# Linear terms regrouped, squares and copies on ScalarE, six GpSimd sums a step, full tanh and low part 32 columns wide

**Profiler page.** One profiled execution on the slowest core, in us unless ns is written; L12 is line 12 of the kernel. 1 busy time (PEld: TensorE's weight loads), 2 busy tenths in 40 slices (PEclk: granted clock), 3 DMA queues, 4 the chain that ended last, 5 costly groups with the idle time before them and its releaser, 6 DMA issues.

```text
span 1718.8 us, 98239 instructions
## 1 busy us (share of the span) xinstructions
PE 1532.6 (89%) x36904; PEld 1233.0 (72%) x36904; DVE 1487.3 (87%) x8828; ACT 1046.6 (61%) x7466; POOL 1052.9 (61%) x4105
## 2 busy tenths in 40 slices
PE   0046777899999999999999999999999999999998
PEld 0015666677887877778877787778787777788776
DVE  6988888789988999899989999899989998999942
ACT  2206666566666666666666666666666666666631
POOL 0545666566666666666666666666666666666610
PEclk9995555699999999999999999999999999999999
DMA  8200000000000000000000000000000000000000
GB/s 321 110 0 3 4 4 4 3 4 4 4 4 28 4 4 4 4 29 4 4 4 29 4 4 4 28 4 4 4 4 29 4 4 4 28 5 4 4 26 13
DMA packets 9200, 32.66 MB, mean 19 GB/s; under 512 B 658, under 2 KB 914, under 8 KB 7571
## 3 DMA queue, kind: packets, MB, share of 16 engines
q1 hardware_dynamic: 8722, 26.39, 4.1%
HBM read 22.20 MB, written 4.19 MB: 15 GB/s over the span
## 4 chain that ended last, share of the span: by engine, by line
PE 77%; DVE 3%; issue 1%; ACT 1%; DVEq 0%; POOL 0%; POOLq 0%
PE rec L437 46%; PE ps_up L512 10%; PE ps_y L533 9%; PE ps_gate L512 9%; DVE r L742 1%; PE ps_had L478 1%; PE ps_up L478 1%; ACT t_parts L342 0%; DVE y_sb L784 0%; DVE q_sq L684 0%; DVE t_parts L650 0%; ACT xh_hi L389 0%; DVE hid L768 0%; DVE rec L690 0%; DVE rec L702 0%
## 5 line engine op out<-in xcount | busy, mean ns | idle before, releaser
L342 ACT ACTIVATE t_parts<-r 128x16 f16<-128x16 f32 x2048 | 425.1, 208 | 544.7 <-DVE r L742 480.9
L437 PEld LDWEIGHTS rec<-t_parts,c_lo 128*128 128x128 f16 x16384 | 496.3, 97 | 297.6 <-ACT t_parts L342 271.7
L437 PE MATMUL rec<-t_parts,c_lo 128*128 128x32 f16 x16384 | 586.2, 179 | 76.9 <-ACT t_parts L342 73.3
L437 PE MATMUL rec<-t_parts,c_hi 128*128 128x32 f16 x16384 | 633.8, 179 | 0.9
L437 PEld LDWEIGHTS rec<-t_parts,c_hi 128*128 128x128 f16 x16384 | 526.5, 97 | 22.7
L742 DVE TENSOR_REDUCE r<-rec 128x16 f32<-128x64 f32 x2048 | 424.0, 222 | 106.0 <-PE rec L437 72.0
L870 POOL TENSOR_TENSOR p_move<-p_drive,p_decay 128x32 f32<-128x32 f32 x768 | 220.9, 288 | 322.1 <-ACT p_decay L360 322.1
L345 ACT ACTIVATE t_full<-r 128x16 f32<-128x16 f32 x2048 | 408.3, 199 | 0.0
L650 DVE TENSOR_TENSOR t_parts<-t_full,t_parts 128x16 f16<-128x16 f32 x2048 | 405.8, 198 | 1.6 <-ACT t_full L345 0.2
L873 POOL TENSOR_TENSOR push<-push,p_move 128x32 f32<-128x32 f32 x768 | 194.2, 253 | 60.1
L684 DVE SCALAR_TENSOR_TENSOR q_sq<-r 128x32 f32<-128x32 f32 x768 | 164.5, 214 | 17.6
(11 more groups left out here) (101 smaller groups left out, 2383.2 us busy)
## 6 DMA issues: line engine op xcount, KB each, us to landing
track<-in_w_up SPq DMA_DIRECT2D x1, 4096.0 KB, 15.2
wd_buf<-in_w_gate SPq DMA_DIRECT2D x1, 4096.0 KB, 23.3
raw<-in_w_down SPq DMA_DIRECT2D x1, 4096.0 KB, 27.5
track<-in_x_state SPq DMA_DIRECT2D x1, 4096.0 KB, 12.4
x_res<-in_x_rows SPq DMA_DIRECT2D x8, 512.0 KB, 3.6
out_rows<-y_sb SPq DMA_DIRECT2D x8, 512.0 KB, 2.9
raw<-in_coupling SPq DMA_DIRECT2D x1, 1024.0 KB, 5.6
h<-in_hadamard SPq DMA_DIRECT2D x1, 64.0 KB, 14.8
```

Source lines behind the costliest of these rows:

```text
L342: act.activation(t_parts[:, i % 2, 2 * x:2 * x + 2, 0, :], half(r[:, i, :], x).rearrange("p (k b) -> p k b", b=B), ACT.Tanh, scale=AQ[i] / ...
L437: done = pe.matmul(wide[h][:, 0:copies, 0:moving, o:o + B], w[:, kt, a * P:(a + 1) * P], src.broadcast_to((P, copies, moving, B)), start=( ...
```

**Old kernel.**

| | us |
|---|---|
| median of 3 runs | 1721.63 |
| profiled execution | 1720.57 |
| its span | 1718.8 |
| PE busy | 1532.6 (89%) |
| VectorE (DVE) busy | 1487.3 (87%) |
| ScalarE (ACT) busy | 1046.6 (61%) |
| GpSimd (POOL) busy | 1052.9 (61%) |
| 900 to 1100 us: 273 instances of L345 `t_full`, 16 columns, mean | 0.199 |
| same stretch: 272 of L650, low part, 16 columns, mean | 0.199 |
| same stretch: 102 of L360, a scaled copy of 32 columns, mean | 0.213 |

**Computes.**

```python
def _derivative(q, p, drive, coupling, bias):
    i_couple = jnp.tanh(q) @ coupling.T                 # 512 x 512
    dq = q - q ** 3 / 3.0 - p + drive + i_couple + bias
    dp = EPSILON * (q + ALPHA - BETA * p)
    return (dq, dp)

def _rk4_step(q, p, drive, coupling, bias):
    dq1, dp1 = _derivative(q, p, drive, coupling, bias)
    dq2, dp2 = _derivative(q + 0.5 * DT * dq1, p + 0.5 * DT * dp1, drive, coupling, bias)
    dq3, dp3 = _derivative(q + 0.5 * DT * dq2, p + 0.5 * DT * dp2, drive, coupling, bias)
    dq4, dp4 = _derivative(q + DT * dq3, p + DT * dp3, drive, coupling, bias)
    q_next = q + DT / 6.0 * (dq1 + 2 * dq2 + 2 * dq3 + dq4)
    p_next = p + DT / 6.0 * (dp1 + 2 * dp2 + 2 * dp3 + dp4)
    q_next = jnp.clip(q_next, -CLAMP, CLAMP)
    p_next = jnp.clip(p_next, -CLAMP, CLAMP)
    return (q_next, p_next)
# 256 steps one after the other for 8 sequences of width 512; every q_next then goes
# through a gated feed-forward layer of 2048 hidden units (with Walsh-Hadamard
# rotations before and after the nonlinearity), and its output is added to x
```

**Modification.**

`base_slot` is now built from sums over 96, 96 and 64 columns on GpSimd (`rest`, `r0_rest`, `r1_rest`), whose terms ScalarE makes by scaled copies (`p_terms`, `r0_terms`, `r1_terms`); the remaining linear term of the newest r is put into VectorE's `base` or the constant of the cubic (`CUBIC`). The square is made by ScalarE. The fp32 tanh and the low part are made once for 32 columns. GpSimd's work of a stage waits for the stage's cubic. The p of the inner stages is no longer formed. The arrays and semaphores that change with it are left out below.

```diff
--- before.py
+++ after.py
@@ -54,10 +54,37 @@
 
 AQ = [A[3], A[0], A[1], A[2]]
 
-BASE = [float(np.float32(AQ[0] / a)) for a in A[:3]]
-
-BASE_EXCESS = BASE[0] + 2 * BASE[1] + 2 * BASE[2] - 1
-assert float(np.float32(BASE_EXCESS)) == BASE_EXCESS
+def f32(v):
+    return float(np.float32(v))
+
+
+E = [a * EPSILON for a in A[:3]]
+Z = [a * EPSILON * BETA for a in A[:3]]
+
+
+KEEP = [1 - Z[0]]
+KEEP += [1 - Z[1] * KEEP[0]]
+KEEP += [1 - Z[2] * KEEP[1]]
+
+
+CUBIC = [f32(AQ[0] + AQ[0] / A[0]), AQ[1], AQ[2], f32(AQ[3] + 2)]
+R0_TO_1 = f32(AQ[0] / A[1] - E[0] * AQ[0])
+R0_TO_2 = f32(AQ[0] / A[2] + Z[1] * E[0] * AQ[0])
+R1_TO_2 = -E[1] * AQ[1]
+R1_TO_3 = f32(1 + Z[2] * E[1] * AQ[1])
+R2_TO_3 = f32(2 - E[2] * AQ[2])
+
+
+R0_TO_3 = 1 - Z[2] * Z[1] * E[0] * AQ[0] - (
+    (R1_TO_3 - Z[2] * E[1] * AQ[1]) * (CUBIC[0] - AQ[0])
+    + (R2_TO_3 + E[2] * AQ[2]) * (R0_TO_1 + E[0] * AQ[0])
+    + (CUBIC[3] - AQ[3]) * (R0_TO_2 - Z[1] * E[0] * AQ[0]))
+assert abs(f32(R0_TO_3) - R0_TO_3) < 1e-9
+
+
+P_FACTORS = [-KEEP[0], -KEEP[1], -KEEP[2], 1 + P_SELF]
+R0_FACTORS = [R0_TO_2, R0_TO_3, P_FROM[0] * AQ[0]]
+R1_FACTORS = [R1_TO_3, P_FROM[1] * AQ[1]]
 
 BODY_STEPS = 2
 SLOTS = 4 * BODY_STEPS
...
@@ -342,31 +367,36 @@
                     act.activation(t_parts[:, i % 2, 2 * x:2 * x + 2, 0, :],
                                    half(r[:, i, :], x).rearrange("p (k b) -> p k b", b=B),
                                    ACT.Tanh, scale=AQ[i] / S).then_inc(thi_ready[i][x], 1)
-                    act.activation(half(t_full[:, :], x), half(r[:, i, :], x), ACT.Tanh,
-                                   scale=AQ[i] / S).then_inc(tfull_ready[i][x], 1)
-
-                c = A[i] * EPSILON
+                act.activation(t_full[:, :], r[:, i, :], ACT.Tanh,
+                               scale=AQ[i] / S).then_inc(tfull_ready[i], 1)
+
                 src = r[:, i, :]
                 if i == 0:
                     act.wait_ge(rclip_ready, now)
                     src = r_clip[:, :]
-                if i < 3:
-                    act.activation(p_drive[:, i, :], src, ACT.Copy,
-                                   scale=c * AQ[i]).then_inc(pdrive_ready[i], 1)
-                    if i:
-                        act.wait_ge(pnext_ready[i], now)
-                    else:
-                        act.wait_ge(p_ready, now)
-                    act.activation(p_decay[:, i, :], p[:, i, :], ACT.Copy,
-                                   scale=c * BETA).then_inc(pdecay_ready[i], 1)
-                act.activation(p_part[:, i, :], src, ACT.Copy,
-                               scale=P_FROM[i] * AQ[i]).then_inc(ppart_ready[i], 1)
+                act.activation(q_sq[:, i, :], src, ACT.Square,
+                               scale=(AQ[i] / 3) ** 0.5 * AQ[i] / S).then_inc(sq_ready[i], 1)
                 if i == 0:
-                    act.activation(p_part[:, 4, :], p[:, 0, :], ACT.Copy,
-                                   scale=P_SELF).then_inc(pself_ready, 1)
+                    act.wait_ge(p_ready, now)
+                    for f, factor in enumerate(P_FACTORS):
+                        act.activation(p_terms[:, f, :], p[:, :], ACT.Copy,
+                                       scale=factor).then_inc(pterms_ready, 1)
                 if i == 1:
-                    act.wait_ge(push_ready[0], now)
+                    for f, factor in enumerate(R0_FACTORS):
+                        act.activation(r0_terms[:, f, :], r_clip[:, :], ACT.Copy,
+                                       scale=factor).then_inc(r0terms_ready, 1)
+                    act.wait_ge(rest_ready, now)
+                    act.wait_ge(base_ready[0], now)
                     q_high(now, at)
+                if i == 2:
+                    for f, factor in enumerate(R1_FACTORS):
+                        act.activation(r1_terms[:, f, :], r[:, 1, :], ACT.Copy,
+                                       scale=factor).then_inc(r1terms_ready, 1)
+                    act.activation(p_from[:, 0, :], src, ACT.Copy,
+                                   scale=P_FROM[2] * AQ[2]).then_inc(pfrom2_ready, 1)
+                if i == 3:
+                    act.activation(p_from[:, 1, :], src, ACT.Copy,
+                                   scale=P_FROM[3] * AQ[3]).then_inc(pfrom3_ready, 1)
 
             def ffn(c, j, n, s, had, gate, down):
                 if down and s == 3:
@@ -452,10 +482,8 @@
                 couple(i, c_lo, 1, (0, 1, 2, 3), 1)
                 for h in range(2):
                     if h == 0:
-                        pe.wait_ge(tlo_ready[i][0], now)
+                        pe.wait_ge(tlo_ready[i], now)
                     couple(i, c_hi, 0, (2 * h, 2 * h + 1), 2)
-                    if h == 0:
-                        pe.wait_ge(tlo_ready[i][1], now)
                     couple(i, c_hi, 1, (2 * h, 2 * h + 1), 2, last=True).then_inc(prod_ready[i][h], 1)
 
             def rotate(c, n, x, recur, had_at):
@@ -639,18 +667,18 @@
                               ALU.mult).then_inc(scales_step, 1)
 
             dve.wait_ge(cond_in, 16)
+            dve.wait_ge(drive_set, KT)
             dve.wait_ge(scales_step, 6)
             for x in range(2):
                 dve.tensor_scalar(half(r[:, 0, :], x), half(q_cond[:, :], x), S / AQ[0], None,
                                   ALU.mult).then_inc(r_ready[0][x], 1)
 
-            def t_low(i, x, now):
-
-                dve.wait_ge(tfull_ready[i][x], now)
-                dve.tensor_tensor(t_parts[:, i % 2, 2 * x:2 * x + 2, 1, :],
-                                  half(t_full[:, :], x).rearrange("p (k b) -> p k b", b=B),
-                                  t_parts[:, i % 2, 2 * x:2 * x + 2, 0, :],
-                                  ALU.subtract).then_inc(tlo_ready[i][x], 1)
+            def t_low(i, now):
+
+                dve.wait_ge(tfull_ready[i], now)
+                dve.tensor_tensor(t_parts[:, i % 2, :, 1, :],
+                                  t_full[:, :].rearrange("p (k b) -> p k b", b=B),
+                                  t_parts[:, i % 2, :, 0, :], ALU.subtract).then_inc(tlo_ready[i], 1)
 
             def clip(now, first):
 
@@ -671,66 +699,43 @@
                                          scalar=AQ[0] / S, in1=q_parts[:, bass.ds(at, SW)],
                                          op0=ALU.mult, op1=ALU.subtract).then_inc(qlo_ready, 1)
 
-            def stage(s, now, at, first):
+            def stage(s, now, at, u_at, first):
                 i = s % 4
                 src = r_clip[:, :] if i == 0 else r[:, i, :]
 
-                def square():
+                def cubic():
+
+                    dve.wait_ge(sq_ready[i], now)
+                    dve.scalar_tensor_tensor(out=f_slot, in0=q_sq[:, i, :], scalar=CUBIC[i], in1=src,
+                                             op0=ALU.subtract, op1=ALU.mult,
+                                             reverse0=True).then_inc(fq_ready[i], 1)
+
+                def base():
 
                     if i:
                         dve.wait_ge(r_ready[i][1], now)
+                    if i == 0:
+                        dve.wait_ge(p_ready, now)
+                        in0, scale, in1 = p[:, :], -1.0, track[:, bass.ds(u_at, SW)]
+                    elif i == 1:
+                        dve.wait_ge(rest_ready, now)
+                        in0, scale, in1 = r_clip[:, :], R0_TO_1, p_terms[:, 0, :]
+                    elif i == 2:
+                        dve.wait_ge(r0rest_ready, now)
+                        in0, scale, in1 = r[:, 1, :], R1_TO_2, r0_rest[:, 0, :]
                     else:
-                        dve.wait_ge(rclip_ready, now)
-                    dve.scalar_tensor_tensor(out=q_sq[:, i, :], in0=src,
-                                             scalar=-AQ[i] * (AQ[i] / S) ** 2 / 3, in1=src, op0=ALU.mult,
-                                             op1=ALU.mult).then_inc(sq_ready[i], 1)
-
-                def cubic():
-                    dve.wait_ge(sq_ready[i], now)
-                    dve.scalar_tensor_tensor(out=f_slot, in0=q_sq[:, i, :], scalar=AQ[i],
-                                             in1=src, op0=ALU.add, op1=ALU.mult).then_inc(fq_ready[i], 1)
-
-                def rest():
-
-                    if i < 3:
-                        dve.wait_ge(push_ready[i], now)
-                        in0, scale, in1 = r_clip[:, :], BASE[i], push[:, i, :]
-                    else:
-
-                        dve.wait_ge(accpush_ready, now)
-                        in0, scale, in1 = r[:, 3, :], 2.0, acc_push[:, :]
+                        dve.wait_ge(r1rest_ready, now)
+                        in0, scale, in1 = r[:, 2, :], R2_TO_3, r1_rest[:, 0, :]
                     dve.scalar_tensor_tensor(out=base_slot, in0=in0, scalar=scale, in1=in1,
-                                             op0=ALU.mult, op1=ALU.add).then_inc(bpush_ready[i], 1)
-
+                                             op0=ALU.mult, op1=ALU.add).then_inc(base_ready[i], 1)
 
                 if i == 0:
```

(124 more changed lines are left out.)

**Outcome.** New time over old: 1.0275, so slower.

The changed kernel takes 1768.49 us (median of 4 runs, 1766.86 to 1769.02) against 1721.25 us for the kernel before on the same chip (median of 4). The ratio is 1.0275, with a 95% interval of 1.0257 to 1.0293: slower by 47 us, or 0.046 us in each of 1024 stages. The forecast was 1729 us, 1696 to 1762.

What follows compares the result with a forecast made beforehand. The loop of tanh, coupling products, sums and next tanh was taken to set each stage, not TensorE's 89%. 0.79 + 0.40 + 0.25 = 1.44 us against 1.43, times 1024 about 10 us more: 1729 us, range 1696 to 1762.

Steps and rivals of the forecast that it cites:

- near cancellation: Per stage, on-time low parts against c_hi waiting for all 32 columns: 1.44 us against 1.43, about 10 us over 1024 stages.
- the sum 0.79 + 0.40 + 0.25 = 1.44 us: Every stage: c_hi products start near 0.79 us instead of 0.70, reduction 0.40 later, next tanh 0.25 after that.
- late low parts: Second low parts on VectorE, late while GpSimd works beside it, should go: up to 0.14 us in about half the stages.
- The first way to a faster kernel: Stages delayed by GpSimd and long VectorE queues more often than in the eight read: stage 1.41 us, kernel 1700 us.

**Why the prediction was wrong.**

**What was forecast.** The forecast was a near cancellation: a gain, because low parts (VectorE's difference between the fp32 or full tanh and the fp16 tanh) that came late beside GpSimd's work would be on time, and a loss, because the `c_hi` products (with the high part of the coupling matrix) have to wait for a low part of all 32 columns. It put the new stage at 1.44 us against 1.43 before, the kernel at 1729 us, and slower at even odds. The kernel became 47 us slower, 1768.5 against 1721.3, outside the range of 1696 to 1762.

**The main cause, and it was foreseen in kind.** The loss comes from the full tanh and the low part made once for 32 columns, which all `c_hi` products wait for. Put alone into the kernel before, they made it 59.3 us slower (1780.0 us), and the changed kernel with both in halves again took 1673.4 us, 47.3 us less than the kernel before. In the trace of the changed kernel the c_hi products start 0.82 us after the stage's first tanh instead of 0.70, and everything behind them moves along. That the full tanh would start near 0.33 us and end at 0.53, because it needs the second reduction, held: it measured 0.32 to 0.53.

**The step that failed: the sum 0.79 + 0.40 + 0.25 = 1.44 us.** These are the start of the `c_hi` products, the time from there to the reduction, and from there to the next tanh. It measured 0.82 + 0.40 + 0.26 = 1.48. The path was right and its terms were too small, each by about 0.01 us: the low part began at 0.57 instead of 0.56 and took 0.19 instead of 0.18, the products came 0.06 us after its end (0.76) instead of 0.05, and the next tanh 0.26 after the reduction instead of 0.25. Two of the four are hand-overs between engines that the rows used gave no certain price for. From the tanh's end to the low part they had 0.03 us, and 0.04 was measured. From the low part's end to `c_hi` they had none, since the `c_hi` products were already running then. The nearest hand-over was the one from ScalarE's first tanh to `c_lo`, 0.07 us from its end at 1000.43 to the product (`c_lo` is the low part of the coupling matrix; the kernel before):

```profile
1000.47 0.48 PEld L437 LDWEIGHTS rec<-t_parts,c_lo 128*128 128x128 f16 x16
1000.50 0.56 PE L437 MATMUL rec<-t_parts,c_lo 128*128 128x32 f16 x16
```

With these 0.07 us from the low part's end to `c_hi`, the sum is 0.74 + 0.07 + 0.40 + 0.25 = 1.46. An error of 0.04 us is 3% of a stage, but the forecast difference was 0.01, and times 1024 the error is 41 us, nearly all of the miss (1729 to 1768 is 39). The range of ±33 us stood for ±0.03 us a stage, no more than three such roundings.

The Trainium skill, Perfetto Trace Analysis, section Per-engine timelines, says that the shown length of a VectorE or ScalarE operation ends with the acknowledged write, and that the semaphore's way to the other engines comes after it and is in no record. The trace agrees: 0.04 us from the end of the tanh to the low part and 0.05 from the low part's end to the first `c_hi` weight load are gaps between records. How much of them is the semaphore's way no run here shows.

**The gain was real, and it was lost.** The forecast had late low parts disappear, and they did: each `c_hi` run read in the changed kernel is 0.57 us, where the longest before took 0.70 to 0.73. It did not name a second gain: before, a feed-forward operation of 0.34 us late in VectorE's queue put off the reductions of some stages to 0.53 us behind the start of the `c_hi` products, and after, they come at 0.40 or 0.41. With the wide tanh and low part taken out, all of the rest is worth 47.3 us; no run tells the shares of the two apart. But a stage has one length, that of its longest path. With the whole low part ahead of the `c_hi` products, each of the 17 stages read is 1.47 to 1.49 us, the short ones (1.35 before) as well as the long (1.52 before). The forecast had this form: every stage of one length, set against the mean before. At its 1.44 us the short stages would have lost 0.09 and the long won up to 0.08. At 1.48 what stood at 1.35 lost 0.13, and what stood at 1.49 to 1.52 won at most 0.04. The near cancellation hung on the 0.04 us. The first way to a faster kernel that the forecast named, more delayed stages before than in the eight read, did not hold: 18 stages read average 1.43 us too.

**What bounds the kernel.** TensorE is busy 90% after and 89% before, and the granted clock is 1.00 in the stretch from 530 to 1330 us in both. That reading held: the loop of tanh, products and reduction sets the time. With the full tanh and the low part in halves again the same 36904 matmuls are done in a span of 1671.5 us instead of 1767.2, and TensorE is busy 89% of it too, so that its busy share doesn't tell what bounds the kernel. Of the drop of VectorE from 87% to 72% and of GpSimd from 61% to 29% little was left here, 12 us (1780.0 with the wide tanh and low part alone, 1768.5 with the whole change), since with the wide tanh and low part the stages read were 1.48 to 1.50 us even with the old queues.

**The cause of the late low parts.** The forecast put it to GpSimd's work beside VectorE's. The traces bear it out, though no run isolated it: before, a low part begun at 1010.52 beside a GpSimd sum of 1010.51 to 1010.76 took 0.27 us and ended at 1010.79. Of the 84 low parts between 1000 and 1060 us 34 took 0.20 us or more, and each of these began 0.01 to 0.10 us after the start of a GpSimd sum and ended 0.02 to 0.04 us after that sum's end. The forecast put it as work beside GpSimd's, and that alone is not enough: the low part of 1000.56 began 0.15 us after a sum that ran to 1000.70, and took 0.17. Between 900 and 1100 us the longest low part of 16 columns was 0.272 us before and 0.226 with the regrouped sums and halves. The Trainium skill, SBUF — State Buffer, section Who interferes with whom, calls the port pair that VectorE and GpSimd share "an exclusive lock"; the long low parts that end right after the sum agree with that.

**What to carry to other kernels.**

When a loop hands data from engine to engine, cutting an operation in halves lets the next engine start on the first half; joining the halves saves an instruction on an engine with room and makes the next engine wait for all of it (the `c_hi` products came 0.12 us later here). Where two operations follow one another, as the tanh and the low part do, both have to be in halves: the low part alone in halves brought 15 us, the tanh alone nothing, both 95. Write the path as start to start with every hand-over in it (0.04 to 0.07 us here), since with 1024 turns 0.01 us is 10 us. And price two changes made at once by each alone as well: here they were +59.3 and -47.3 us, and +47 together, because one set the length of every plain stage and hid most of what the other freed.

**What the runs showed of the hardware.**

A second semaphore wait ahead of a VectorE operation is not free, even when the first was met 0.2 us sooner. In the changed kernel with the full tanh in halves and one 32-column low part behind them, with two waits one after the other the low part started 0.11 us after the tanh that it waited for, with one 0.04, and the kernel took 1836.5 against 1768.5 us. The Trainium skill, Perfetto Trace Analysis, section Identifying Dependency Chains, notes that an instruction which waits on several engines may get separate semaphore instructions ahead of it; here both waits were on ScalarE. The 0.07 us are what this pair of runs shows for the second wait; whether such an instruction stood there it does not show.

For these small operations width hardly counts. A tanh of 32 columns took 0.213 us and one of 16 took 0.199, so that the wide one is cheaper in work than two halves and dearer in the loop, where the first half used to be ready 0.2 us sooner (it ended 0.32 us after the stage's first tanh, the wide one ends at 0.53).
